# Rescheduling the routing work of the first two batch pairs around the end of attention

**Profiler page.** One profiled execution on the slowest core, in us unless ns is written; L12 is line 12 of the kernel. 1 busy time (PEld: TensorE's weight loads), 2 busy tenths in 40 slices (PEclk: granted clock), 3 DMA queues, 4 the chain that ended last, 5 costly groups with the idle time before them and its releaser, 6 DMA issues.

```text
span 1060.1 us, 18839 instructions
## 1 busy us (share of the span) xinstructions
PE 1005.4 (95%) x6086; PEld 452.1 (43%) x6086; DVE 918.1 (87%) x1436; ACT 806.0 (76%) x1555; POOL 444.2 (42%) x543
## 2 busy tenths in 40 slices
PE   2699999999999999999999999988999999999998
PEld 1123222333332223323323223222577788788786
DVE  3989999999999999999999998995488888877865
ACT  1078888888888888898888888888657666766654
POOL 5333242754323434333243332012266656655564
PEclk8589999999999999999999999999899999999999
DMA  5353552442534516425254252300431441343140
GB/s 131 85 100 77 126 128 62 101 99 56 112 86 86 113 52 121 84 59 113 62 112 93 50 103 75 58 12 2 161 145 38 179 171 52 139 170 126 66 179 20
DMA packets 72338, 100.85 MB, mean 95 GB/s; under 512 B 9712, under 2 KB 61680, under 8 KB 70192
## 3 DMA queue, kind: packets, MB, share of 16 engines
q1 hardware_dynamic: 71536, 98.93, 37.0%
q10 hardware_dynamic: 704, 0.72, 0.2%
HBM read 69.47 MB, written 30.15 MB: 94 GB/s over the span
## 4 chain that ended last, share of the span: by engine, by line
PE 80%; DVE 13%; issue 2%; POOL 2%; ACT 1%; DMA 1%; SPq 0%; ACTq 0%; DVEq 0%; POOLq 0%
PE pv_ps L1176 21%; PE ring_ps L1164 15%; PE pair_ps L1151 10%; DVE neg_max L757 9%; PE ring_ps L1183 4%; PE ring_ps L1185 4%; PE ring_ps L1184 4%; PE pv_ps L1256 3%; PE pv_ps L1258 3%; PE pv_ps L1257 3%; PE pair_ps L1136 3%; PE ring_ps L1120 2%; PE pair_ps L1183 1%; PE pair_ps L1185 1%; PE pair_ps L1184 1%
## 5 line engine op out<-in xcount | busy, mean ns | idle before, releaser
L757 DVE TENSOR_REDUCE neg_max<-pair_ps 128x2 f32<-128x1024 f32 x512 | 597.9, 1218 | 32.0 <-PE pair_ps L1151 27.2
L1076 ACT ACTIVATE probs<-ring_ps 128x512 f32<-128x512 f32 x1024 | 537.7, 603 | 94.2 <-PE ring_ps L1164 81.7
L1164 PE MATMUL ring_ps<-rows_all 50*128 50x512 bf16 x1024 | 281.7, 387 | 3.8 <-ACT probs L1076 1.6
L1176 PE MATMUL pv_ps<-probs,v_all 128*32 128x512 f32 x2048 | 276.9, 613 | 1.3 <-ACT ctxT L952 0.7
L1151 PE MATMUL pair_ps<-rows_all 48*128 48x512 bf16 x1024 | 232.1, 394 | 28.1 <-DVE neg_max L757 15.1
L1164 PEld LDWEIGHTS ring_ps<-rows_all 50*128 50x128 bf16 x1024 | 74.8, 94 | 268.2 <-ACT probs L1076 199.0
L615 POOL TENSOR_TENSOR gate_wgt<-gate_act,rows_all 128x512 f32<-128x512 f32 x88 | 113.4, 1291 | 108.5 <-ACT gate_act L1031 108.3
L678 POOL CAST max_split<-neg_max 128x32 bf16<-128x32 f32 x32 | 6.7, 210 | 263.9 <-DVE neg_max L757 263.9
L1151 PEld LDWEIGHTS pair_ps<-rows_all 48*128 48x128 bf16 x1024 | 52.7, 94 | 123.5 <-DVE neg_max L757 69.6
L1031 ACT ACTIVATE gate_act<-ring_ps 128x512 f32<-128x512 f32 x128 | 77.2, 603 | 13.2 <-PE ring_ps L1185 13.0
L1183 PE MATMUL ring_ps<-xnT_hi,w_gu_hi 128*128 128x512 f32 x192 | 80.6, 420 | 2.6 <-DVE hidden_lo L905 2.6
(11 more groups left out here) (133 smaller groups left out, 1320.0 us busy)
## 6 DMA issues: line engine op xcount, KB each, us to landing
rows_all<-route_scratch SPq DMA_DIRECT2D x11, 1536.0 KB, 11.5
q_scratch<-q_split SPq DMA_DIRECT2D x96, 128.0 KB, 2.4
rows_all<-q_scratch SPq DMA_DIRECT2D x62, 192.0 KB, 5.2
rows_all<-k_scratch SPq DMA_DIRECT2D x62, 192.0 KB, 5.8
k_scratch<-k_split SPq DMA_DIRECT2D x92, 128.0 KB, 2.4
v_all<-route_scratch SPq DMA_DIRECT2D x5, 1536.0 KB, 8.6
rows_all<-route_scratch SPq DMA_DIRECT2D x11, 512.0 KB, 8.2
xin<-n_L_attn_embeddings_dram SPq DMA_DIRECT2D x16, 256.0 KB, 8.6
```

The source lines that it names most:

```text
L757: nc.vector.reduce_max(neg_max[:, half, :, pair, t], pair_of(("max", b, n)), AX.X, negate=True).then_inc(pair_taken, 1)
L1076: nc.scalar.activation(probs[:, g % 2, k % GH], slot(("score", b, k)), ACT.Exp, scale=SCALE).then_inc(probs_done, 1)
L1164: nc.tensor.matmul(slot(("score", b, GH * u + j)), k_rows[b % 2][rows, pair, t * 128:(t + 1) * 128], q_rows[b % 2][rows, pair, :], start=T ...
L1176: last = nc.tensor.matmul(pv_ps[32 * j:32 * j + 32, :], v_ext[b % 2][:, t, GH * grp + j], probs[:, u % 2, j], start=t == 0, stop=t == NT - 1)
```

**Starting point.**

| what | before |
|---|---|
| time, median of 3 runs | 1057.24 us (1057.18 to 1058.99) |
| the profiled execution: its own time, its span | 1061.89 us, 1060.1 us |
| busy share of the span: PE, DVE, ACT, POOL | 95%, 87%, 76%, 42% |
| 400 to 640 us (attention): PE, DVE, ACT busy of 240 | 234.37, 227.35, 208.16 us |
| granted clock at 735 to 740, 740 to 745, 745 to 750, 750 to 755 us | 1.00, 0.80, 0.50, 0.67 |
| first expert matmul; slot 7's route turned on TensorE | 754.14 us; 777.07 us |
| one expert matmul of 512 columns in the chain of waits, at full clock | 0.23 us |

**Reference program.**

```python
x = L0_attn_embeddings                                   # (16, 512, 128)
x = x + attention(layernorm(x), w_qkv)                   # 16 heads of 8, softmax(q k / sqrt(128)) v
h = layernorm(x)
w, i = top_k(softmax(h @ gate_w.T), 2)                   # 8 experts, two kept, weights renormalised
routed = zeros(N, 8).at[rows, i].set(w / (sum(w) + 1e-9))
gate, up = split(einsum('th,ehq->teq', h, gate_up_proj), 2)
x = x + sum(einsum('teq,eqh->teh', silu(gate) * up, down_proj) * routed[:, :, None], axis=1)
```

**Modification.** Two tables of slot numbers replace the one for the second pair. The first pair's steps move by one to six slots; the second pair's transposes, logits and exponential move from slots -6 to 2 to slots -11 to -2, which lie in units 253 to 257, and its division, ranking and routing weights are laid over slots -1 to 7. The layer norm statistics of batches 2 and 3 leave the middle of attention (`moments`, periods 12 and 13) for slots -26 and -25 (units 245 and 246). The arithmetic stays as it is.

```diff
@@ the list of jobs
-                elif name == "moments" and 0 <= period - EARLY_MOMENTS < 2 * EARLY:
+                elif name == "moments" and 0 <= period - EARLY_MOMENTS < GROUP:
                     yield name, period - EARLY_MOMENTS, 0
@@ the slots of the steps
-            SECOND = {-27: -6, -26: -5, -25: -4, -24: -3, -23: -2, -22: -1, -20: 0, -19: 1, -18: 2, -17: 3, -16: 4, -15: 4,
-                      -14: 5, -13: 5, -12: 6, -11: 6, -10: 7, -9: 7, -8: 8, -7: 9, -6: 9}
+            MOVED = ({-31: -37, -29: -27, -27: -25, -26: -24, -25: -23, -24: -22, -23: -21, -22: -20, -20: -18, -19: -17,
+                      -18: -16, -17: -15, -16: -15, -15: -14, -14: -13, -13: -13, -12: -12, -11: -11, -10: -11, -9: -10,
+                      -8: -6, -7: -5, -6: -4},
+                     {-56: -26, -55: -26, -53: -25, -52: -25, -47: -22, -45: -21, -43: -20, -41: -18, -31: -19, -29: -18,
+                      -27: -11, -26: -10, -25: -9, -24: -8, -23: -7, -22: -6, -20: -4, -19: -3, -18: -2, -17: -1, -16: 0, -15: 1,
+                      -14: 2, -13: 3, -12: 4, -11: 5, -10: 6, -9: 7, -8: 8, -7: 9, -6: 9})
@@ def group_at(n, offset):
-                if offset in SECOND and n == SECOND[offset]:
-                    return 1
+                for j, moved in enumerate(MOVED):
+                    if offset in moved and n == moved[offset]:
+                        return j
                 j, rest = divmod(n - offset, SPAN)
-                return j if rest == 0 and 0 <= j < B // GROUP and not (j == 1 and offset in SECOND) else None
+                kept = not (0 <= j < len(MOVED) and offset in MOVED[j])
+                return j if rest == 0 and 0 <= j < B // GROUP and kept else None
@@ VectorE's expert_slot(n)
                     b = batch_in(n, AT_STATS)
-                    if b is not None and b >= 2 * EARLY:
+                    if b is not None and b >= GROUP:
                         stats(b)
                     b = batch_in(n, AT_MV)
-                    if b is not None and b >= 2 * EARLY:
+                    if b is not None and b >= GROUP:
                         mean_var(b)
```

More of the change, by code:

```diff
@@ L77, in attention_moe_kernel @@
             JOBS.append((None, u + word.count("+") - word.count("-"), name))
+    GROUP = 2
     SLOTS, FIRST, LATE, EARLY = E * B, -48, 0, 2
@@ L187, in attention_moe_kernel @@
         with ExitStack() as one:
-            GROUP = 2
             GT = GROUP * NT
```

**After the run.** Faster: a run takes 0.55% less time than it did.

The changed kernel takes 1054.01 us (median of 16 runs, 1052.78 to 1056.70) where the kernel before took 1059.11 us in the same comparison (16 runs, 1056.89 to 1065.56). The ratio is 0.9945, with a 95% interval of 0.9929 to 0.9960: faster by 4 to 7.5 us. The profiled execution took 1054.03 us, its span is 1052.2 us.

What follows compares the result with a forecast made beforehand. Bounds: VectorE and TensorE to unit 243, ScalarE's exponentials alternating with TensorE to 754 us, VectorE in slots 2 to 7. The sum 1.5 + 1 + 4 - 1 = 5.5 us gave 1051.7 us, between 1047.5 and 1056.5.

Steps and rivals of the forecast that it cites:

- VectorE's relief: Attention up to unit 243 and the last maximum: centring and statistics leave 3.4 us of VectorE's path; about half, 1.5 us, gained.
- the transposes: End of attention: one second-pair transpose moves from the half-clock stretch into a unit with slack, perhaps 1 us gained.
- the gain of the first slots: Expert slots 2 to 6: exponential before the first Silu and ranking spread give about 4 us back.
- the late route: Batch 0's route, copied behind the last exponentials, lands when GpSimd wants it or up to 2 us after; 1 us off.
- the forecast's half of its 1.0: Batch 1's centring, 1.0 us, leaves the path to the last maximum; about half of the 3.4 us including it is gained.
- The other side: First expert slots: late route idles TensorE some 3 us, clock falls to 0.5, 1060 us; slower by over 0.2%: 0.08.

**Why the prediction was right, and where its sum was not.**

The forecast was 5.5 us faster, 1051.7 us, from a before of 1057.2 us; the medians differ by 5.1 us and the ratio of 0.9945 makes it 5.8 us. The direction and the size of the gain were right. That the size came so near is in part luck. At like clock, that is between runs of nearly the same mean granted clock, the gain is 3.3 us (1057.3 to 1054.0 us); the other 1.8 us come from the clock, which the sum did not have. Of its terms VectorE's relief held, the transposes had the wrong sign, and the gain of the first slots was smaller and was lost whole to the late route.

**The main cause.** The gain comes from work taken off VectorE where it is nearly full, and from fewer runs at a low mean clock. The first expert slots, for which most of the edit was made, give nothing in the change as it stands. The statistics moved alone give 1057.65 us against 1059.59 before; with the first pair's steps moved too and the second pair left where it was, the kernel takes 1054.35 us; the whole change takes 1054.01 us. These are 1.9, 3.3 and 0.3 us. The 1.9 and 3.3 carry the clock's fluctuation with them. Of the 3.3 us that are left at like clock the statistics are worth 1.2 to 1.3 and the first pair's centring 0.5; the rest is not traced to a step. At like clock before stands at about 1057.3 us (0.977), the statistics alone at 1056.0 (0.976 to 0.977) and the change at 1054.0 us (0.976 to 0.980). How much of the 3.3 us of the first pair's steps is there at equal clock is not shown: 1.25 us by one run each at 0.977, nothing at 0.979 (1053.83 against 1053.35 to 1054.35 us). The change's runs are seldom at the lower clocks (13 of 16 are at 0.976 or more), those of before mostly are (only 8 of 23 are at 0.976 or more).

These shares hold for this order only. With the statistics and the second pair's steps moved and the first pair's left where they were, four runs at 0.976 to 0.979 took 1052.0 to 1052.9 us, 1.2 us less than the change at like clock; eight of twelve had a lower clock, and the median was 1059.10 us. So the second pair's steps are worth some 3 us where the clock holds and the route is early, and the first pair's steps, which make the route late, cost 1.2 us there, but win 5.1 us in the median (3.4 us by the ratios to before, 0.9977 and 0.9945).

The 8.0 us between the two profiled executions are not the gain: 0.9 us is the start, 2.1 the statistics, 0.5 the centring and 1.5 a spell of half clock at 716 to 720 us that before's execution had. The last 3.0 us, from copy 62 of the context to the first expert matmul, contain before's second spell, from 743 to 753 us.

**"Half of 3.4 us" for VectorE's relief: 1.5 us.** Right at full clock, by another way. The statistics are 2.5 us of VectorE's work in a stretch where it was busy for 227 of 240 us; 2.06 us of it reached the times of ScalarE's context copies (one every four units), not half, since nothing there repays VectorE's time. About 0.8 us is then lost again where the moved statistics hold up a low part for which TensorE waits 0.80 us: with the statistics alone put back into the changed kernel that wait was gone, the copies lost 2.15 us at the 54th of 64 and 1.4 us at the 62nd, and the runs at like clock 1.3 us. The centring off the last maximum's path brought 0.5 us, the forecast's half of its 1.0: the transpose of the last maxima came 3.51 us earlier in the change's trace, of which 3.01 had been there before.

**"One transpose moves out of the half-clock stretch": 1 us.** This step failed. Moving the second pair's steps made attention's end longer by 1.7 us (first expert matmul at 745.99 us with them moved, 744.81 us without, in a trace that ran 0.5 us later all the way; both at full clock there). It puts a chain of transpose, copy and low part into unit 254, where TensorE waits 1.36 us for the low part; in the kernel before it had waited 1.39 us there for the route. One wait took the place of the other. The forecast had called that unit one with slack.

**"About 4 us back in the first slots."** The mechanism was right, the size too large for the whole stretch. Slots 2 to 6 took 12.47 us before, 12.48 us with the exponential and ranking put back, 9.40 us in the change, and 8.54 us with the route read in time (754.88 to 763.42 us): 3.9 us. But from the first expert matmul to slot 7's route, before took 23.07 us and the kernel with the route in time 20.32 us: 2.75 us. The rest was lost in the slots on either side, 4.58 us instead of 4.07 between the multiplications of slots 0 and 2, for one. The table load shows in the profile as 1.28 us. The Trainium skill, on the page "ScalarE: Activation LUTs" under "What ACT_TABLE_LOAD costs", gives about 1283 ns and a drain of about 1380 ns besides. The first agrees; in this case's trace the load of 762.48 us is over at 763.77 us, where the exponential starts, directly behind the activation that ended at 762.46 us, so no drain of that size shows there.

**"I take 1 us off" for the late route.** This term was mis-sized most. From the first expert matmul to slot 7's route the kernel took 23.07 us before and 23.09 us after: all that the slots gained was lost again at the first products. The chain there was named right: copy behind the last exponentials, then 1.94 us to write and 4.49 us to read. But GpSimd's first product started at 750.77 us, 1.85 us later than where the gate alone released it, the third waited again, and TensorE idled 3.23 us and then ran about 3 us at half clock. With the three route steps alone put back to their earlier slots that stretch took 20.3 us, 2.8 us less, and the kernel 1052.1 us, 1.9 us less. The cost is there only where attention's end is fast: in a trace of the late route whose clock had fallen at 740 us, the first expert matmul came at 751.72 us, no product waited for the route, and the stretch took 20.3 us again. The late route also hid the second pair's effect: whether its exponential stood before the first slot or at slot 2, the third product started at 754.6 to 754.7 us.

**The other side: the clock.** The forecast saw the fall as a rival at the first slots, at 1060 us. It happened there in the change's profiled execution, 0.66 from 755 to 760 us behind the 3.23 us of waiting, and that execution took 1054.03 us: the event came, its price did not. What the forecast did not see is that the kernel before had itself been profiled with two spells at half clock, and that the run's clock moves the time more than any term of the sum: the kernel with the first pair's steps put back ran at 1052.0 to 1052.9 us at a mean clock of 0.976 or more and at 1056.8 to 1062.4 us below. Its one trace, 1056.79 us, was at 0.50 from 740 to 750 us. The Trainium skill, on the page "TensorE: Matmul & The Clock Gate" under "Part 1: The HAM clock gate", says that the clock has a half and a full rate, goes by how busy TensorE has lately been, and that the number of slow matmuls at a kernel's start differs from run to run of the same kernel. The traces agree on the two rates, 0.50 and 1.00, and on falls behind waits of TensorE; what they add is that one instruction sequence, late in the kernel, fell in one execution and not in another.

**What stays open** is which step makes low clocks rare. The kernel with no wait over 0.5 us in unit 254 had none below 0.976 in 5 runs; kernels with a wait of 1.4 us there had few (3 of 16 for the change, 2 of 8 with the route alone put back), half (5 of 10 with the exponential late, 7 of 12 with the statistics alone moved) or many (8 of 12 with the first pair's steps put back, 8 of 10 with the statistics put back). Taken together it is 18 of 49 with the first pair's steps moved and 47 of 71 without, before counted in. That points to these steps, but the kernel with the statistics put back, which has them moved, speaks against them as the sole cause, and only one execution of each kernel was traced.

**What to carry to other kernels.**

When work is shifted past a stage boundary, follow each datum to its first reader: a copy that slips behind one more unit of an in-order engine moved a 6.4 us write and read onto the path and ate all that the first slots had gained. The way to see it is to put the one step back alone, and to look at what GpSimd's first product waits for. Moving a producer out of the way of an in-order wait helps only if nothing else with the same kind of chain takes its place, as the second pair's low part did. A change can look worthless only because another part of it hides its effect, so take the parts out one by one in more than one order. And where a profile shows a spell of half clock, look at the spread of the kernel's own runs, sorted by mean clock, before adding up terms of a microsecond: compare kernels at like clock first, then count how often each falls.

**What the runs showed of the hardware.**

The cost of a spell at half clock is not a constant of the kernel but of the execution. With the same program on the same chip, runs of the kernel with the first pair's steps put back fell into groups: 1052.0 to 1052.9 us at a mean clock of 0.976 to 0.979, 1056.8 to 1058.2 at 0.972 to 0.973, and 1060.0 to 1062.4 at 0.965 to 0.969. In the traces, a stretch of the same instructions took 11.72 us at full clock and 13.18 us with the clock at 0.50 for part of it. A spell need not follow a long wait: with the statistics alone moved the clock fell at 739 us behind waits of 0.47 and 1.39 us. Away from such spells the machine repeats itself closely: between context copies 1 and 49, over 515 us, the traces of before and after drift apart by 0.1 us, so that a step of 1.03 us at one copy can be read as the price of one group of eight VectorE instructions.
